# Layer 3's expert choice moved into the stream between the layers, its slots into the last linear attention

## The diff under test

The block `route` is gone. In `between_layers` each sequence gets three more events after its `ln_turn`: logits on TensorE, an exponential on ScalarE, and softmax and choice on VectorE, which write `hot` and `taken` of that sequence. The counts over all tokens, the slots and the experts of the tiles are computed at the front of `linear_attention`'s block. `place` no longer waits inside; the waits for all four sequences follow the 32 stores. The new lines of the slots repeat the operations of the old `route`.

```diff
-    def route(n, xnT_all, router, rbias, rank, k_best, slots, experts, shares=None):
...
-        pool.wait_ge(placed[q.b], 16 * slots.shape[1] * NT)
...
-    def between_layers(seqs2, seqs3, slots, shares):
+    def between_layers(seqs2, seqs3, slots, shares, hot, taken):
...
-                           (1.26, "ln_norm"), (1.29, "ln_turn")):
+                           (1.26, "ln_norm"), (1.29, "ln_turn"), (1.31, "logits"), (1.315, "r_exp"), (1.32, "r_hot")):
...
+            psl = ps(c, n_ + "psl", [P, BATCH, NT, E3])
+            pr = sb(c, n_ + "pr", [P, NT, E3])
+            eq = sb(c, n_ + "eq", [P, NT, E3])
+            best = sb(c, n_ + "best", [P, NT])
...
+                        elif kind == "logits":
+                            pe.matmul(psl[:, b], ones3[:], B["l3_rbias"].unsqueeze(1).to_broadcast([PARTS, NT, E3]), start=True, stop=False)
+                            pe.wait_ge(*freed_of("ln_turn", b))
+                            for t in range(NT):
+                                ins = pe.matmul(psl[:, b, t], tile_cols(seqs3[b].xT, t), W["l3_router"][:], start=False, stop=t == NT - 1)
+                            ins.then_inc(logits_made, 1)
...
+                        elif kind == "r_exp":
+                            act.wait_ge(r_shifted, b + 1)
+                            act.activation(pr[:], pr[:], ACT.Exp).then_inc(r_exped, 1)
...
+                        elif kind == "logits":
+                            dve.wait_ge(logits_made, b + 1)
+                            link(dve.tensor_reduce(best[:], psl[:, b], X, ALU.max))
+                            dve.tensor_tensor(pr[:], psl[:, b], bcast(best[:], E3), ALU.subtract).then_inc(r_shifted, 1)
+                        elif kind == "r_hot":
+                            mine = slice(b * NT, (b + 1) * NT)
+                            rank = W["rank8"][:].unsqueeze(1).to_broadcast([P, NT, E3])
+                            dve.wait_ge(r_exped, b + 1)
+                            link(dve.tensor_reduce(best[:], pr[:], X, ALU.add))
+                            link(dve.reciprocal(best[:], best[:]))
+                            link(dve.tensor_tensor(pr[:], pr[:], bcast(best[:], E3), ALU.mult))
+                            link(dve.tensor_reduce(best[:], pr[:], X, ALU.max))
+                            link(dve.tensor_tensor(eq[:], pr[:], bcast(best[:], E3), ALU.is_equal))
+                            link(dve.tensor_tensor(eq[:], eq[:], rank, ALU.mult))
+                            link(dve.tensor_reduce(best[:], eq[:], X, ALU.max))
+                            link(dve.tensor_tensor(hot[:, mine], rank, bcast(best[:], E3), ALU.is_equal))
+                            link(dve.tensor_copy(taken[:, :, mine].rearrange("p e t -> p t e"), hot[:, mine]))
...
-    def linear_attention(q, beside, held, weights, bases):
+    def linear_attention(q, seqs, hot, taken, slots, experts, held, weights, bases):
...
+                    pool.memset(within[:, :, 1:], 1.0)
+                    pool.memset(within[:, :, 0:1], 0.0).then_inc(masked, 1)
                     pool.memset(v[:, :, D:D + 1], 1.0).then_inc(ones_s, 1)
-                    beside(pool)
+                    pool.wait_ge(slots_set, 1)
+                    for s in seqs:
+                        place(pool, s, x3_rows, slots)
+                    for s in seqs:
+                        pool.wait_ge(placed[s.b], 16 * NT)
 
                 @block.tensor
                 def _(pe):
+                    flat = taken[:].rearrange("p e t -> p (e t)")
+                    pe.matmul(psc[:, 0].rearrange("p e t -> p (e t)"), W["earlier"][:], flat, start=True, stop=True)
+                    pe.matmul(psc[:, 1].rearrange("p e t -> p (e t)"), ones_sq[:], flat, start=True, stop=True).then_inc(counted, 1)
...
+                    link(dve.memset(one, 1.0))
+                    dve.wait_ge(counted, 1)
+                    dve.wait_ge(masked, 1)
+                    totals = psc[:, 1].rearrange("p e t -> p (e t)")
+                    link(dve.tensor_tensor_scan(before[:].rearrange("p e t -> p (e t)"), within[:].rearrange("p e t -> p (e t)"),
+                                                totals, 0.0, ALU.mult, ALU.add))
+                    link(dve.tensor_scalar(tiles, before[:, :, N - 1], P / 2 - 0.5, 1.0 / P, ALU.add, ALU.mult))
+                    link(dve.tensor_scalar(tiles, tiles, WHOLE, None, ALU.add))
+                    link(dve.tensor_scalar(tiles, tiles, -WHOLE, None, ALU.add))
+                    link(dve.tensor_tensor_scan(upto, one, tiles, 0.0, ALU.mult, ALU.add))
+                    link(dve.tensor_tensor(first, upto, tiles, ALU.subtract))
+                    link(dve.tensor_scalar(first, first, float(P), None, ALU.mult))
+                    link(dve.tensor_tensor(before[:], before[:], psc[:, 1], ALU.subtract))
+                    link(dve.tensor_tensor(before[:], before[:], psc[:, 0], ALU.add))
+                    link(dve.tensor_tensor(before[:], before[:], bcast(first, N), ALU.add))
+                    link(dve.tensor_tensor(hot[:], hot[:], before[:].rearrange("p e t -> p t e"), ALU.mult))
+                    link(dve.tensor_reduce(slot_f[:, 0], hot[:], X, ALU.add))
+                    dve.tensor_copy(slots[:], slot_f[:]).then_inc(slots_set, 1)
+                    link(dve.tensor_tensor(later[:], upto[0:1].unsqueeze(1).to_broadcast([1, n_tiles, E3]),
+                                           bcast(W["tile_ids"][:, 0:n_tiles], E3), ALU.is_le))
+                    link(dve.tensor_reduce(tile_e[:], later[:], X, ALU.add))
+                    dve.tensor_scalar(experts[:], tile_e[:], E3 - 1.0, None, ALU.min)
...
+        hot3, taken3 = sb(c, "l3_hot", [P, TOK_TILES, E3]), sb(c, "l3_taken", [P, E3, TOK_TILES], BF16)
-            between_layers(seqs, seqs3, slots, shares)
-        with layer():
-            route("r3_", xnT3, W["l3_router"], B["l3_rbias"], W["rank8"], 1, slots3, experts3)
+            between_layers(seqs, seqs3, slots, shares, hot3, taken3)
-            linear_attention(seqs3[-1], lambda pool: [place(pool, q, x3_rows, slots3) for q in seqs3], held3, a["l3_experts"], base_dram)
+            linear_attention(seqs3[-1], seqs3, hot3, taken3, slots3, experts3, held3, a["l3_experts"], base_dram)
```

More of the change, by code:

```diff
@@ L1938, in _ @@
                             dve.tensor_scalar(chosen[:], cum[:, 0:2], E2 - 1.0, None, ALU.min).then_inc(chosen_s, 1)
[L1940 to L1956, removed]
-    def route(n, xnT_all, router, rbias, rank, k_best, slots, experts, shares=None):
[L1961 to L2058, removed]
-                                           bcast(W["tile_ids"][:, 0:n_tiles], n_e), ALU.is_le))
-                    link(dve.tensor_reduce(tile_e[:], later[:], X, ALU.add))
-                    dve.tensor_scalar(experts[:], tile_e[:], n_e - 1.0, None, ALU.min)
@@ L2486, in between_layers @@
                                       "qk_sub", "exped", "kv_made", "kv_s", "ones_s"))
+            logits_made, r_shifted, r_exped = (sem(n_ + k) for k in ("logits_made", "r_shifted", "r_exped"))
             ln_sum, ln_centre, ln_square, ln_var, ln_std, ln_norm = (
@@ L2728, in _ @@
                                               ).then_inc(ring_v, 1)
-    def linear_attention(q, beside, held, weights, bases):
+    def linear_attention(q, seqs, hot, taken, slots, experts, held, weights, bases):
         n, xT = f"a3{q.b}_", q.xT
+        n_tiles, N = experts.shape[-1], TOK_TILES
         with ExitStack() as c:
@@ L2749, in linear_attention @@
                                      "y_s", "y_out", "step", "ones_s", "out_turned", "out_kept", "out_made"))
-            held_loaded = sem(n + "held_loaded")
+            within = sb(c, n + "within", [P, E3, N])
+            before = sb(c, n + "before", [P, E3, N])
+            count = sb(c, n + "count", [P, 4, E3])
+            slot_f = sb(c, n + "slot_f", [P, 1, N])
+            later = sb(c, n + "later", [1, n_tiles, E3])
+            tile_e = sb(c, n + "tile_e", [1, n_tiles])
+            psc = ps(c, n + "psc", [P, 2, E3, N])
+            tiles, upto, first, one = (count[:, i] for i in range(4))
+            held_loaded, masked, counted, slots_set = (sem(n + k) for k in ("held_loaded", "masked", "counted", "slots_set"))
             with nc.Block() as block:
```

## What the kernel has to compute

```python
def _L3_ffn_ref(x, W1, b1, W2, b2, Wr, br):
    routing_logits = (x @ Wr + br) / TEMPERATURE
    routing_probs = jax.nn.softmax(routing_logits, axis=-1)
    indices = jnp.argmax(routing_probs, axis=-1)
    ...
        mask = (indices == i).astype(x.dtype)[..., None]
        xi = x * mask
        h = jax.nn.relu(xi @ W1[i] + b1[i])
        out = out + (h @ W2[i] + b2[i])
```

## Where the time went without the edit

| what | us |
|---|---|
| median of 3 runs (2640.46 to 2657.13) | 2649.01 |
| the profiled execution's own time | 2652.49 |
| its span | 2650.7 |
| first gather of `between_layers` starts | 2228.9 |
| start of the first gather of the last group of eight | 2424.01 |
| last copy of `linear_attention` (ScalarE) ends | 2519.05 |
| first weight copy of `switch_tiles` (VectorE) starts | 2542.44 |

### Its profile

The page is one execution under the profiler, slowest core; times in us unless marked ns, Lnnn a source line. Parts: engine busy times, 40 slices in busy tenths (PEclk is TensorE's granted clock), DMA queues, the critical chain, the costliest instruction groups (busy, mean ns, idle before and its releaser), DMA issues. The chain is left out here.

```text
span 2650.7 us, 43723 instructions
## 1 busy us (share of the span) xinstructions
PE 2198.0 (83%) x15454; PEld 1281.8 (48%) x15454; DVE 1640.9 (62%) x3396; ACT 1262.5 (48%) x1914; POOL 836.8 (32%) x1046
## 2 busy tenths in 40 slices
PE   3778878885589898998999779999999798785765
PEld 2455546563234444444444434444443697454565
DVE  6666676662575674765756877777775254555334
ACT  2334434423165666666566335665666453333144
POOL 1235253345010010110200023433323476664243
PEclk8788899887699999999999789999999999897578
DMA  2111100002211110020111002121211653111213
GB/s 67 34 55 51 49 19 1 2 3 77 64 43 45 39 56 28 21 63 21 39 45 39 12 10 76 55 84 49 80 56 39 196 154 96 40 41 31 91 56 102
DMA packets 116405, 140.99 MB, mean 53 GB/s; under 512 B 23729, under 2 KB 94546, under 8 KB 111159
## 3 DMA queue, kind: packets, MB, share of 16 engines
q1 hardware_dynamic: 75391, 92.69, 12.2%
q0 software_dynamic: 13696, 32.02, 4.0%
q10 hardware_dynamic: 27126, 13.75, 1.8%
HBM read 85.64 MB, written 52.21 MB: 52 GB/s over the span
## 5 line engine op out<-in xcount | busy, mean ns | idle before, releaser
L1766 DVE TENSOR_REDUCE a_mpart<-a_mx 128x1 f32<-128x512 f32 (+3 forms) x1216 | 745.6, 656 | 293.9 <-PE a_mx L1500 167.0
L1674 ACT ACTIVATE a_prob<-a_st 128x1024 f32<-128x1024 f32 (+3 forms) x768 | 608.5, 812 | 516.5 <-PE a_st L1533 374.4
L1497 PE MATMUL a_mx<-a_ka,a_qa 96*128 96x512 bf16 (+3 forms) x1536 | 436.5, 342 | 62.6 <-DVE a_mpart L1766 29.2
L1530 PE MATMUL a_st<-a_qa,a_ka 96*128 96x512 bf16 (+3 forms) x1536 | 419.6, 335 | 24.4 <-ACT a_prob L1674 13.9
L1548 PE MATMUL a_acc<-a_prob,a_v_aug 128*9 128x512 f32 (+3 forms) x3072 | 325.4, 500 | 0.0
L1497 PEld LDWEIGHTS a_mx<-a_ka,a_qa 96*128 96x128 bf16 x1536 | 143.4, 100 | 343.3 <-DVE a_mpart L1766 162.5
L1533 PE MATMUL a_st<-w_mask_t,identb 128*128 128x128 bf16 x1024 | 212.1, 226 | 0.0
L1530 PEld LDWEIGHTS a_st<-a_qa,a_ka 96*128 96x128 bf16 x1536 | 147.6, 100 | 125.1 <-ACT a_prob L1674 25.4
L1421 POOL DMA_INDIRECT x_rows<-l_xn,l_slots x128 | 125.3, 979 | 258.8 <-ACT a_prob L1674 246.2
L1500 PE MATMUL a_mx<-w_mask_q,identb 128*128 128x128 bf16 x768 | 168.2, 228 | 0.0
L2074 POOL DMA_INDIRECT b_back<-y_rows,l_slots x128 | 134.1, 1047 | 72.1 <-issue 36.2
(11 more groups left out here) (465 smaller groups left out, 4157.9 us busy)
## 6 DMA issues: line engine op xcount, KB each, us to landing
a_qa<-q_parts_dram SPq DMA_DIRECT2D x96, 192.0 KB
a_ka<-k_parts_dram SPq DMA_DIRECT2D x96, 192.0 KB
x_rows<-zeros SPq DMA_DIRECT2D x25, 512.0 KB, 3.6
t_xs<-x_rows ACTq DMA_DIRECT2D x40, 256.0 KB, 2.8
y_rows<-t_y POOLq DMA_DIRECT2D x40, 256.0 KB
q_parts_dram<-a_parts SPq DMA_DIRECT2D x24, 256.0 KB
k_parts_dram<-a_parts SPq DMA_DIRECT2D x24, 256.0 KB
t_held<-in_l_experts SPq DMA_DIRECT2D x7, 768.0 KB, 14.0
```

What stands on the lines that cost most here:

```text
L1497: ins = pe.matmul(to, qa[G % NQ][0:QK_PAD, h0 + k, qi * P:(qi + 1) * P], ka[G % NQ][:, h0 + k, lo:hi], start=not masked_first, stop=k == p ...
L1530: ins = pe.matmul(to[:, lo:HALF], ka[G % NQ][:, h, j * P:(j + 1) * P], qa[G % NQ][0:QK_PAD, h, ch * HALF + lo:(ch + 1) * HALF], start=True ...
L1674: act.activation(prob[:, k_at % NP_, 2 * pair:2 * pair + 2, lo:HALF], sring[s % 2][:, :, lo:HALF], ACT.Exp, scale=1.0 if alibi(G // NG) el ...
L1766: dve.tensor_reduce(mpart[:, G % 2, h0:h0 + per, qi, piece], slot[:, 0:per * width].rearrange("p (k w) -> p k w", k=per), X, ALU.max).then ...
```

## Expected

The prediction took one serial chain, from the last sum of gathered rows to the end of `place`'s stores, as the bound. Savings of 20.5 and 9.5 us, less 1.5, gave about 28.5 us less: 2620.5 us, likely 2613 to 2633.

## Timing with the edit

New time over old: 0.9964, so close to no change.

The changed kernel takes 2638.82 us (median of 8 runs, 2634.38 to 2643.76), the kernel before 2648.49 us (8 runs): ratio 0.9964, 95% interval 0.995 to 0.9978. That is 0.36% faster, and above the forecast range.

What follows compares the result with a forecast made beforehand.

Steps and rivals of the forecast that it cites:

- The routing behind the last `xT`: Between the last transposed xn and the slots: only the last sequence's part stays, so the first store comes 20.5 us earlier.
- The stores: GpSimd's stores of `place`: three waits for landing between sequences shrink from 10.5 us to ordinary gaps, 9.5 us less.
- The last sequence's linear attention would not become the limit: Beside the stores: linear attention, started 25 us earlier and held up some 5 us by the slots, ends before the stores.
- The charge of 1.5 us for the stream: Before the last sum: sequence 2's choice delays its attention 4 to 6 us, against 7.75 us of VectorE idle; costs 1.5.
- The strongest way to a slower kernel: Added events' in-order waits stall gathers and sums of four sequences 10 us each: 2660 us; slower by over 1%, chance 0.04.

## Review

### Why the prediction was right about the path and wrong about the stream

The change was to save 28.5 us and saved 9.7. Behind the last copy of `xT`, the transposed xn, the kernel got 30.8 us shorter, as forecast. But the stream between the layers, from the first gather to the end of that copy, got 20.0 us longer, because the events added for sequences 0 to 2 stand where they hold up TensorE, ScalarE and VectorE.

**The routing behind the last `xT`: right.** The forecast was 14.3 us from `xT` to the slots: 4.8 for 8 of 32 tiles of logits, 3 for softmax and choice, 1.2 for one block boundary, 5.3 for counts and slots. It took 13.6 us (3.7, 3.1, 1.5 and 5.2), where the kernel before took 32.7.

**The stores: right.** They were to lose about 9.5 us by waiting once instead of after every sequence. They went from 50.3 to 40.6 us. With only that edit the kernel before took 2639.43 us, against 2648.07 without it, about as much less as the whole change gained.

**The last sequence's linear attention would not become the limit: right.** Its last copy ended at 2511.82 us, ahead of the last store's 2517.54.

**The charge of 1.5 us for the stream: wrong, and the whole miss.** The step was that the choice of sequence 2 would delay that sequence's attention by 4 to 6 us, most of it covered by the 7.75 us for which VectorE stood idle before its last sum of gathered rows. The stream grew by 20.0 us, from 221.0 to 241.0. Three things lie behind that.

First, the 7.75 us stand at the very end, once. From 2293 us on VectorE of the kernel before waited for a gather that one time only, as its waits from 2293 to 2440 us show:

```profile
DVE b_acc L2672 <- DMA b_back<-y_rows,l_slots: 7.8, 1, 7.8
```

So the delays of sequences 0, 1 and 2 add up, where the forecast counted one. The spacing of `xT` copies grew by 7.0, 8.4 and 5.0 us, which with the start, 0.4 us shorter, is the 20.0.

Second, the delay of one sequence was larger: from the turn of xn to VectorE's first query and key work it took 14.3 us for sequence 2, where the kernel before took 7.0. And at the end ScalarE had less slack than VectorE. In the kernel before, its copy of the attention of sequence 2 ended at 2435.37 us, and its last gate, behind that copy, waited 3.18 us for the last sum:

```profile
2438.55 0.42 ACT L2619 ACTIVATE b_gate<-b_acc 128x256 f32<-128x256 f32 x1 [3.18 <-DVE b_acc L2672]
```

In the changed kernel that copy ended at 2451.22 us, behind the last sum, and VectorE stood 5.40 us for the gate.

Third, the price of a sequence is set by where the events stand. The main cause of the small gain is TensorE's logits directly behind the turn of xn: they wait there for ScalarE's copy of `xT`, run 3.58 us, and push back the shared product (layer 2's shared weights, for the next sequence), which used to run during that copy, and the query and key products behind it. With VectorE's and ScalarE's part of the choice already moved behind the query, key and value products, moving those logits there too took the stream from 238.3 to 221.7 us and the kernel from 2632.37 to 2616.11 us, with no work taken away. Moving VectorE's and ScalarE's part alone, and with it VectorE's wait of 4.8 us for the exponential, took the stream from 241.0 to 238.3 us and the median from 2638.82 to 2632.37 us, with intervals of the ratio that overlap (0.995 to 0.9978, 0.9929 to 0.9967). The parts were moved in this order only, so the two figures are not each part's own price.

How much of the logits' price is their wait for `xT`, the lower clock behind it or their own length stays open: with the logits between the shared product and the query and key products, four runs took 2613.41 to 2634.08 us, too far apart to tell.

**The strongest way to a slower kernel** that the prediction saw had named the mechanism, in-order waits of the added events that stall all sequences, but at 10 us each and for the gathers as well. It came at 5.0 to 8.4 us, three times, for the compute engines alone; the gathers kept their pace (205.4 us from the first to the last issue before, 205.0 after).

The Trainium skill, "PSUM — Partial Sum Buffer", section "Engine vs sequencer instructions", says that the queues of ScalarE and VectorE are strictly first in, first out, and that matrix products of TensorE start and complete in program order. The trace agrees: in sequence 2 the shared product began at 2411.81 us, behind the logits, although without them it had followed the turn at once (2397.75 and 2399.48 us in the kernel before), and ScalarE began the exponential, asked for at 2412.47 us, at 2416.97, after its copy of that product.

With logits, exponential and choice of sequences 0 to 2 all moved behind the query, key and value products, the kernel takes 32 us less than the one before (2616.11 against 2648.07), somewhat more than the forecast, so the sum failed on the placement and not on what the path was worth.

### What to carry to other kernels

Idle time seen once at the end of a pipelined stream is not slack of each of its rounds: look in every round for the wait that ends last, and multiply what is added by the number of rounds. In an in-order stream an added event costs what it holds up, so put it where its engine already waits for something else, not where its own input has just been asked for. When a change both shortens a tail and adds to a loop, compare the two stages separately, each from a point that both traces share.

### What the runs showed of the hardware that was not expected

The logits of one sequence, 16 matrix instructions (128x8, fp32), took 3.58 us in the changed kernel, where the granted clock from 2405.3 to 2415.1 us was 0.52, mostly the lower level of 1.2 GHz, and 1.95 us in the kernel that has them, and the choice, behind the query, key and value products, in a stretch from 2400.4 to 2413.0 us at a granted clock of 1.00 (2.4 GHz). The lines are of the view by stretches, of the changed kernel and then of that other one (busy us of each engine, then granted clock, DMA share, GB/s):

```profile
2405.30:2415.10 9.80, 8.83 (x42) 8.39 (x43) 0.45 (x2) 1.01 (x1) 6.83 (x7) 0.52 0.19 49
```

```profile
2400.40:2413.00 12.60, 11.27 (x59) 6.80 (x59) 10.48 (x28) 6.73 (x12) 8.07 (x8) 1.00 0.13 38
```

So the same instructions cost nearly twice as much close behind the 5.42 us for which TensorE stood idle for the layer norm, where the clock was at the lower level. One program also spread widely: with the logits between the shared product and the query and key products, four runs took 2613.41, 2622.38, 2631.18 and 2634.08 us, in the order of their mean granted clocks of 0.904, 0.901, 0.899 and 0.896. The kernel before went from 2641.37 to 2658.50 us in 20 runs. That the clock is the cause of the spread was not tested.
